# A rebuilt preparation stage ahead of an eight-head attention loop: load order, a joined score and value product, and the output bias

## What was changed

Loads: the vector constants are split, and their first part, the weights fc_t, fp and the rest are queued in this order on one queue; fc_t leaves ScalarE's queue, and both weights leave the ring for memory of their own. The warm-up has 18 products in place of 12. Layer norm: ScalarE normalises half of the tokens of each part. Scores and values: the weights of heads 0 and 1 are made before the scores, and one product per token block with 144 columns gives the scores of all heads and the values of head 0. The biases of key and query are summed and go in with the maximum, read straight from PSUM. VectorE takes the second half of h0_t and of the query row's ReLU from ScalarE; the broadcast of the query weight goes to GpSimd. The values of head 1 come ahead of job 0 and the weights of heads 2 to 7 near its end. The output bias is summed over the heads by VectorE after head 1, closed by two products inside job 3, and added to y after head 4; y starts as a plain ReLU by ScalarE. VectorE adds heads 0 and 1 before it fills the tiles of heads 2 and 3, not after.

```diff
-WARM_UP = 12
+WARM_UP = 18
...
+        w_all = sb("w_all", [P, KQ + H * D])
+        w_kq, w_val = w_all[:, 0:KQ], w_all[:, KQ:].rearrange("p (h d) -> p h d", h=H)
+        kq_sum_rep = sb("kq_sum_rep", [P, P])
+        b_sum = sb("b_sum", [P, H])
+        qk_b_sum = sb("qk_b_sum", [P, 1])
...
-        q0_shift = sb("q0_shift", [P, 1])
+        q_shift = sb("q_shift", [P, H])
+        fp_acc = sb("fp_acc", [P, D])
...
-        wval_ps = bank_pair(0)
-        q0_ps = bank_pair(2)
-        w_kq_ps, bias_ps = banks[:, 5, 3 * P:3 * P + 2 * H], banks[:, 3, 0:2 * H]
+        q0_ps = bank_pair(1)
+        w_kq_ps, bias_ps = banks[:, 5, 3 * P:3 * P + KQ], banks[:, 4, 0:H]
         kq_cols = w_kq_ps.rearrange("p (i h) -> p h i", i=2)
-        bout_ps = banks[:, 4, 0:D]
-        kq_ps = banks[:, 4, 0:T * 2 * H].rearrange("p (t h) -> p t h", t=T)
-        kt_ps, km_ps, rt_ps = banks[0:H, 5, 0:P], banks[:, 5, P:P + H], banks[0:H * T, 5, 2 * P:3 * P]
+        w_first_ps = banks[:, 0, 0:2 * D]
+        kt_ps, km_ps = banks[0:H, 0, 2 * P:3 * P], banks[:, 0, 3 * P:3 * P + H]
+        kqv_ps = banks[:, 3:6, 0:3 * (KQ + D)].rearrange("p b (k c) -> p b k c", k=3)
+        rt_ps = banks[0:H * T, 5, 3 * P:4 * P]
+        w_rest_ps, bout_ps = slot_b[:, 0:(H - 2) * D], slot_b[:, (H - 2) * D:(H - 1) * D]
...
+        def first_values(t):
+            return kqv_ps[:, t // 3, t % 3, KQ:]
...
-            sp.dma_start(vecs[:, :], vecs_in).then_inc(vecs_loaded, 16)
+            sp.dma_start(vecs[:, 0:VEC_FIRST], vecs_in[:, 0:VEC_FIRST]).then_inc(vecs_loaded[0], 16)
+            sp.dma_start(fc_t.rearrange("p h i -> p (h i)"), fc_t_in).then_inc(fc_loaded, 16)
             sp.dma_start(fp.rearrange("p h d -> p (h d)"), fp_in).then_inc(fp_loaded, 16)
+            sp.dma_start(vecs[:, VEC_FIRST:], vecs_in[:, VEC_FIRST:]).then_inc(vecs_loaded[1], 16)
             for i in range(T // 2):
...
-
+            pool.wait_ge(w_kq_ready, 1)
+            pool.tensor_scalar(wq_rep[:, :], ones[:, :], w_kq[:, H:H + 1], None, ALU.mult).then_inc(wq_rep_ready, 1)
+            pool.wait_ge(vecs_loaded[0], 16)
+            pool.tensor_scalar(bn_tmp[:, :, 0], bn[:, :, 3], EPS, None, ALU.add).then_inc(bn_step, 1)
             pool.wait_ge(bn_step, 1)
             pool.tensor_tensor(bn_tmp[:, :, 1], bn_tmp[:, :, 0], minus_half[:, 0:2], ALU.pow).then_inc(bn_step, 1)
             rstd(1, 0)
...
-                last = pe.matmul(kq_cols[:, h, :], fc_t[:, h, :], vec("kq_w"), start=True, stop=True)
-            last.then_inc(kq_product, 1)
-
-            def score_biases():
-                pe.matmul(bias_ps[:, 0:H], vec("k_rep"), vec("fcb"), start=True, stop=True)
-                pe.matmul(bias_ps[:, H:2 * H], vec("q_rep"), vec("fcb"), start=True, stop=True).then_inc(bias_product, 1)
-
-            def value_weights(part):
-                pe.wait_ge(fp_loaded, 16)
-                for h in range(*WEIGHT_PARTS[part]):
-                    last = pe.matmul(block(wval_ps, h), fc_t[:, h, :], fp[:, h, :], start=True, stop=True)
-                last.then_inc(w_product, 1)
-
-
-            for part, (a, b) in enumerate(LN_PARTS[0]):
+            def turn_h0(part):
                 pe.wait_ge(ln[0]["s_out"], part + 1)
-                for t in range(a, b):
+                pe.wait_ge(h0_act_ready, part + 1)
+                for t in range(*LN_PARTS[0][part]):
                     last = pe.transpose(block(slot_b, t), h0[:, t, :], ident)
                 last.then_inc(h0_turned, 1)
-            score_biases()
-            value_weights(0)
-            pe.wait_ge(w_kq_ready, 1)
-            for part, (a, b) in enumerate(LN_PARTS[0]):
-                pe.wait_ge(h0_t_ready, part + 1)
-                for t in range(a, b):
-                    last = pe.matmul(kq_ps[:, t, :], block(h0_t, t), w_kq[:, :], start=True, stop=True)
-            last.then_inc(k_scored, 1)
+
+            def score_bias():
+                pe.wait_ge(kq_sum_rep_ready, 1)
+                pe.matmul(bias_ps, kq_sum_rep[:, :], vec("fcb"), start=True, stop=True).then_inc(bias_product, 1)
+
+            def first_value_weights():
+                pe.wait_ge(fp_loaded, 16)
+                for h in range(2):
+                    last = pe.matmul(block(w_first_ps, h), fc_t[:, h, :], fp[:, h, :], start=True, stop=True)
+                last.then_inc(w_product, 1)
+
+            def other_value_weights():
+                pe.wait_ge(values_ready, 2 * T)
+                for h in range(2, H):
+                    last = pe.matmul(block(w_rest_ps, h - 2), fc_t[:, h, :], fp[:, h, :], start=True, stop=True)
+                last.then_inc(w_product, 1)
+
+            def scores_and_values(t):
+                last = pe.matmul(kqv_ps[:, t // 3, t % 3, :], block(h0_t, t), w_all[:, 0:KQ + D], start=True, stop=True)
+                if t in (5, T - 1):
+                    last.then_inc(k_scored, 1)
 
             def head_values(h):
-                if h == 0:
-                    pe.wait_ge(w_val_ready, 1)
-                else:
+                if h > 1:
                     pe.wait_ge(values_ready, T * h)
-                    pe.wait_ge(w_val_ready, 1 if h < WEIGHT_PARTS[0][1] else 2 if h < WEIGHT_PARTS[1][1] else 3)
+                    pe.wait_ge(w_val_ready, 2)
                 for t in range(T):
                     last = pe.matmul(block(slot_b, t), block(h0_t, t), w_val[:, h, :], start=True, stop=True)
...
+            pe.wait_ge(vecs_loaded[0], 16)
+            pe.wait_ge(fc_loaded, 16)
+            for h in range(H):
+                last = pe.matmul(kq_cols[:, h, :], fc_t[:, h, :], vec("kq_w"), start=True, stop=True)
+            last.then_inc(kq_product, 1)
+            turn_h0(0)
+            score_bias()
+            first_value_weights()
+            turn_h0(1)
+            pe.wait_ge(w_kq_ready, 1)
+            pe.wait_ge(w_val_ready, 1)
+            pe.wait_ge(b_sum_ready, 1)
+            for t in range(T):
+                if t % (T // 2) == 0:
+                    pe.wait_ge(h0_t_ready[t // (T // 2)], 1)
+                scores_and_values(t)
+            pe.wait_ge(wq_rep_ready, 1)
             spread_q0(0)
             pe.wait_ge(k_part_ready, 1)
             pe.transpose(kt_ps, k_part[:, :], ident).then_inc(k_part_turned, 1)
@@ -380,21 +402,20 @@
             pe.matmul(km_ps, ones[0:H, :], k_diag[:, :], start=True, stop=True).then_inc(k_max_spread, 1)
             spread_q0(2)
             spread_q0(3)
-            pe.wait_ge(w_val_ready, 1)
-            value_weights(1)
-            value_weights(2)
-            head_values(0)
+            head_values(1)
 
             def turn_query_rows():
                 pe.wait_ge(r_col_ready, 1)
+                pe.wait_ge(values_ready, T)
                 pe.matmul(rt_ps, r_col[:, :, :].rearrange("p h t -> p (h t)"), ident, start=True, stop=True)\
                   .then_inc(r_turned, 1)
 
             def output_bias():
-                pe.wait_ge(fcb_rep_ready, 1)
-                for h in range(H):
-                    last = pe.matmul(bout_ps, fcb_rep[:, h, :], fp[:, h, :], start=(h == 0), stop=(h == H - 1))
-                last.then_inc(bout_product, 1)
+                pe.wait_ge(fp_acc_ready, H)
+                pe.wait_ge(vecs_loaded[1], 16)
+                pe.wait_ge(values_ready, T * 5)
+                pe.matmul(bout_ps, ones[:, :], fp_acc[:, :], start=True, stop=False)
...
 
             for j in range(len(JOBS)):
                 if j == 0:
-                    pe.wait_ge(w_val_ready, 3)
-                    attend(j, {1: [turn_query_rows], 2: [lambda: head_values(1), output_bias]})
+                    attend(j, {2: [turn_query_rows], T - 2: [other_value_weights]})
                     continue
+                if j == 1:
+                    pe.wait_ge(r_turned_read, 1)
+                if j == 4:
+                    pe.wait_ge(b_out_ready, 1)
                 if j + 1 < H:
                     head_values(j + 1)
-                if j == 1:
-                    pe.wait_ge(b_out_ready, 1)
-                    pe.wait_ge(r_turned_read, 1)
-                attend(j, {T - 2: [lambda: turn_h1(0)]} if j == len(JOBS) - 1 else {})
+                attend(j, {5: [output_bias]} if j == 3 else {T - 2: [lambda: turn_h1(0)]} if j == len(JOBS) - 1 else {})
 
 
...
-
+
+            for part, (a, b) in enumerate(LN_PARTS[0]):
+                act.wait_ge(ln_shift_ready, part + 1)
+                for t in range((a + b) // 2, b):
+                    last = act.activation(h0[:, t, :], x_in[:, t, :], ACT.Identity, bias=ln_shift[:, t:t + 1],
+                                          scale=ln[0]["rstd"][:, t:t + 1])
+                last.then_inc(h0_act_ready, 1)
             act.wait_ge(kq_product, 1)
-            copy(w_kq[:, :], w_kq_ps).then_inc(w_kq_ready, 1)
-            for part in range(2):
-                act.wait_ge(h0_turned, part + 1)
-                act.activation(half(h0_t, part), half(slot_b, part), ACT.Relu).then_inc(h0_t_ready, 1)
-
```

(192 more changed lines are left out.)

23 lines of the change are left out of this document (1 added, 22 removed).

## The computation

```python
h = max(layernorm(x), 0)
# first layer, DIM = 128, HEADS = 8, adj: (1024, 1024) of 0 and 1
feat_proj = (h @ fc_w + fc_b).reshape(bs, n, HEADS, dim).transpose(0, 2, 1, 3)
q = feat_proj @ q_w + q_b
k = feat_proj @ k_w + k_b
masked = leaky_relu(q + swap(k) + (1.0 - adj) * NEG, 0.01)
out = softmax(masked) @ feat_proj
out = out.transpose(0, 2, 1, 3).reshape(bs, n, HEADS * dim)
x = x + sigmoid(out @ fp_w + fp_b + h)
...
x = x + second_layer(max(layernorm(x), 0), adj)
```

## The kernel as it stood

| | before |
|---|---|
| time, median of 3 runs | 224.34 us |
| span of the profiled execution, slowest core | 222.3 us (cores 219.8 to 222.3) |
| TensorE busy | 212.2 us, 95% |
| VectorE busy | 160.4 us, 72% |
| ScalarE busy | 69.8 us, 31% |
| share of TensorE in the chain that ended last | 92% |
| line 419, the attention products, in that chain | 51% |

### Profiler output for the unedited kernel

How to read it: one execution, slowest core, us unless ns; L and a number is a source line. 1 busy time by engine, 2 the same in 40 slices (tenths; PEclk the granted TensorE clock), 3 DMA queues, 4 the chain that set the end, 5 groups by cost and what they waited for, 6 DMA issues and landing times.

```text
span 222.3 us, 3680 instructions; the slowest of 8 cores (219.8 to 222.3 us)
## 1 busy us (share of the span) xinstructions
PE 212.2 (95%) x1523; PEld 196.4 (88%) x1523; DVE 160.4 (72%) x294; ACT 69.8 (31%) x141; POOL 7.0 (3%) x15
## 2 busy tenths in 40 slices
PE   8399999999999999999999999999999999999990
PEld 8398999999999999999999999999887878886760
DVE  0721797999989999999474485766562479995464
ACT  2021654034041040040040040000395978843331
POOL 0400000000010000000000000002030000000000
PEclk9855699999999999999999999999999999999998
DMA  5999005911200202020000000000000000000002
GB/s 120 322 321 327 12 6 133 362 60 77 93 4 0 94 3 94 3 94 0 3 1 0 3 0 3 0 0 3 0 3 0 0 0 0 3 0 0 0 1 94
DMA packets 2976, 12.45 MB, mean 56 GB/s; under 512 B 336, under 2 KB 400, under 8 KB 2320
## 3 DMA queue, kind: packets, MB, share of 16 engines
q1 hardware_dynamic: 2592, 11.40, 15.2%
q10 hardware_dynamic: 368, 0.82, 1.4%
HBM read 11.67 MB, written 0.56 MB: 55 GB/s over the span
## 4 chain that ended last, share of the span: by engine, by line
PE 92%; DMA 4%; ACT 2%; DVE 1%; issue 0%; ACTq 0%; DVEq 0%
PE banks L419 51%; PE banks L468 10%; PE banks L363 6%; PE banks L522 6%; PE banks L504 5%; DMA ring<-in_fc_t 4%; PE banks L371 2%; PE banks L492 2%; PE banks L328 2%; PE banks L438 2%; PE banks L353 1%; PE banks L338 1%; ACT values L596 1%; PE banks L345 1%; PE banks L396 1%; PE banks L443 1%
## 5 line engine op out<-in xcount | busy, mean ns | idle before, releaser
L419 PE MATMUL banks<-values,ring 128*128 128x129 f32 x1024 | 116.1, 275 | 0.0
L419 PEld LDWEIGHTS banks<-values,ring 128*128 128x128 f32 x1024 | 115.1, 192 | 0.2 <-issue 0.2
L795 DVE SCALAR_TENSOR_TENSOR ring<-r_row,p_col,adj_t 128x1024 f32<-128x1024 f32 (+2 forms) x80 | 81.5, 1066 | 16.6 <-PE banks L419 15.6
L555 ACT ACTIVATE values<-v_col 128x8 f32<-128x8 f32 x8 | 1.7, 218 | 81.3 <-PE banks L363 81.3
L814 DVE SCALAR_TENSOR_TENSOR y<-banks,rden,y 128x128 f32<-128x128 f32 x64 | 17.5, 344 | 0.4
L596 ACT ACTIVATE values<-banks,v_col 128x128 f32<-128x128 f32 x64 | 17.3, 380 | 0.0
L363 PE MATMUL banks<-w_val,h_t 128*128 128x128 f32 x128 | 15.6, 275 | 0.0
L363 PEld LDWEIGHTS banks<-w_val,h_t 128*128 128x128 f32 x128 | 14.9, 192 | 0.0
L468 PE MATMUL banks<-conv_hi 128*128 128x512 f32 x34 | 13.8, 405 | 0.0
L468 PE MATMUL banks<-conv_hi,conv_lo 128*128 128x512 f32 x34 | 13.4, 394 | 0.0
L468 PE MATMUL banks<-conv_lo,conv_hi 128*128 128x512 f32 x30 | 11.8, 395 | 0.0
(11 more groups left out here) (145 smaller groups left out, 207.3 us busy)
## 6 DMA issues: line engine op xcount, KB each, us to landing
adj_t<-in_adj_t SPq DMA_DIRECT2D x4, 1024.0 KB, 15.5
r_row<-r_rows SPq DMA_DIRECT2D x7, 512.0 KB, 3.6
layer<-in_raw SPq DMA_DIRECT2D x1, 1472.0 KB, 11.4
ring<-in_fc_t ACTq DMA_DIRECT2D x1, 512.0 KB, 8.5
ring<-in_fp SPq DMA_DIRECT2D x1, 512.0 KB, 9.2
out_t<-ring SPq DMA_DIRECT2D x2, 256.0 KB, 2.0
late<-in_late SPq DMA_DIRECT2D x1, 368.0 KB, 11.7
vecs<-in_vecs SPq DMA_DIRECT2D x1, 336.0 KB, 7.9
```

The lines of the kernel that those rows point to most:

```text
L419: last = pe.matmul(o_block(j, i), block(scores, first + i), values[h % 2][:, t, :], start=(t == 0 and i % 3 == 0), stop=(t == T - 1), skip ...
L555: return act.activation(dst, src, ACT.Copy)
L795: dve.scalar_tensor_tensor(out=ring[:, tile_slot(j, t), cols], in0=r_row[h % R_ROWS][:, cols], scalar=p_col[:, t, h:h + 1], in1=adj_t[:, t ...
```

## Forecast, written ahead of the run

TensorE was taken to bound the kernel from the first attention product on. 224.3 us less 2.5 (work after the start) and 3.8 (start of the tiles) gave about 218; predicted 218.0 us, range 214.5 to 221.0.

## On the chip

Faster: a run takes 3.3% less time than it did.

The kernel after the change takes 216.49 us (median of 4 runs, 216.39 to 216.66) against 224.3 us: a ratio of 0.9665, 95% interval 0.9642 to 0.9689, 7.8 us less. The profiled execution has a span of 214.6 us against 222.3, 7.7 us less.

The account below looks back on a forecast made before the run.

Parts of the forecast that it names:

- Work after the start: From the first tile to the end of head 0: 3.6 us removed, 1.8 added, 0.7 earlier start; about 2.5 us less.
- Small products at full clock: Before the tiles: six more warm-up products fill most of the gap, so the 16 small products take about 1.8 us less.
- An earlier fc_t: Loads at the kernel's start: with less queued ahead of it, fc_t lands about 1 us earlier.
- The start of the tiles: Everything before the tiles, which started at 26.45 us: they start 3 to 4 us earlier net, entered as 3.8 us.
- the charge of 0.5 to 0.9 us for two early weights and wider score products: Before the tiles: two weights made before the scores and wider score products cost 0.5 to 0.9 us.
- denser products may lift the clock before the chain ends, for another 1 to 2 us: Chain from scores to tiles, 6.75 us: clock may rise before its end instead of after 26 us, saving 1 to 2 us.
- The way to the other side: If removed products had lifted the clock at 26 us, head 0 loses some 4 us: about 225.5 us; chance of slower 0.03.
- VectorE's extra sums in slack: After the start of the tiles: VectorE's extra sums, about 4 us, fall into slack later.

## Looking back

### Why the prediction was right, and where a step was off

The forecast was 218.0 us, between 214.5 and 221.0, faster with 0.94. The change took the kernel from 224.3 to 216.49 us (ratio 0.9665, interval 0.9642 to 0.9689).

**The main cause, as the runs show it.** About two thirds of the gain is an earlier start of the score tiles, 21.22 us instead of 26.45 on the slowest core, and most of that, 4.3 of 5.23 us, is TensorE's granted clock. TensorE worked at 0.50 from 9 to 26 us before; after the change it is at 1.00 on three cores until the attention products are well under way and beyond, and on the slowest for all but 3 to 4 us. The 4.3 us are 1.65 in the small products, 1.03 from them to the scores and 1.66 from the end of the scores to the tiles; 0.84 of the rest is the earlier landing of fc_t. At half clock the new kernel needs as long for each of these steps as the old one: 3.54 and 2.88 us on the slowest core with 12 warm-up products, 6.92 us on two cores with the joined product taken apart, where cores at full clock took 5.21.

Two parts hold the clock up together. The longer warm-up bridges the wait for the first weights: with 12 warm-up products put back the changed kernel took 219.16 us, 2.7 us more. The joined product of 144 columns brings the clock back when it has fallen, 0.3 to 3.3 us after it begins on all 11 cores where that can be seen, while with 16-column scores in its place it took 6.9 to 10.1 us on 35 cores of the other kernels. With it taken apart again into 16-column scores and separate values the kernel took about 218.2 us (ratio to before 0.9743, interval 0.9717 to 0.9768), 1.7 us more, with two of its slow cores at half clock for some 10 us, while cores that kept the clock took 211.7 to 212.6 us, no more than with the joined product. The other third is work taken from TensorE inside head 0 and between the first tile and the first product.

**Work after the start (forecast 2.5 us net): right in its sum.** Head 0 was to lose the values of head 1 and most of the output bias, 3.6 us, gain 12 weight products and the small new bias, 1.8 us, and start 0.7 us sooner after the first tile. Measured: 2.42 us inside head 0 and 0.50 us ahead of it, less 0.45 us for the new bias in job 3, 2.5 us in all. A run of the old kernel with 4 instead of 16 bias instructions was 1.37 us faster (0.9940, interval 0.9920 to 0.9960), close to 12 times the 0.112 us of one: what leaves this stretch comes off the time.

**Small products at full clock (forecast 1.8 us): right in size.** They took 1.92 us instead of 3.57, 1.65 us less.

**An earlier fc_t (forecast 1 us): right as a landing, not shown as a gain of its own.** The products that need it start 0.84 us earlier on the slowest core (8.87 against 9.71 us). The new load order alone in the old kernel took 223.43 and 224.28 us against 223.95. On its slowest core fc_t came at 9.28 us, the clock had fallen, and nothing else was won, though the median core started 1.06 us earlier. With 18 warm-up products beside it the ratio was 0.9867 (0.9785 to 0.9950), with those products alone 0.9945 (0.9924 to 0.9967); the intervals overlap, so how much the load order adds is open.

**The start of the tiles (forecast 3 to 4 us, the middle 3.8): mis-sized, it was 5.23.** (The middles of its four terms add up to 3.6, not 3.8.) The term that was off is the charge of 0.5 to 0.9 us for two early weights and wider score products. The stretch that holds them, from the end of the small products to the end of the scores, did not get longer but 1.08 us shorter: 5.23 us instead of 6.31. At half clock the added work costs 0.13 us: with 12 warm-up products the stretch took 6.44 us on the slowest core (2.88 us up to the scores as before, and 3.56 us for 16 instructions of 144 columns against 3.43 for 16 of 16 columns). And part of it now ran at full clock, which the forecast gave to the small products and to the end of the chain, but not to the stretch between them. The term "denser products may lift the clock before the chain ends, for another 1 to 2 us" came true and was well sized: the clock was back by 16 us on the slowest core, and from the end of the scores to the tiles it took 5.20 us instead of 6.86.

**The way to the other side did not come.** It said that the products taken away were those that had lifted the clock at 26 us, so that head 0 would start at half speed. Where the clock fell early, on three cores, it was back between 14 and 15.5 us, while the joined products ran. A trace of that way is there: on cores 4 and 7, which had kept the clock until then, it fell after 20 us, around the start of head 0, and the first 32 attention instructions took 5.45 us instead of 3.81. Neither was the slowest core. The price named for it, some 4 us for half of the tiles, has no row behind it: half of head 0's 128 products, at 0.112 us more for each, would be 7.2 us.

**VectorE's extra sums in slack: right.** Over the 24 us that hold the bias sum TensorE was busy 24.00 us, with VectorE busy for 23.61 of them.

The spans of the cores differ by their clock and by their loads. In the kernel after, the two cores that kept 1.00 nearly throughout (0.997) took 212.2 us, the slowest two, at 0.989 and 0.987, took 214.6. These two lost the clock for 3 to 4 us and had also started their small products last, at 8.87 and 8.88 us against 7.80; a core that lost it first, at 11 us, but had started at 7.98 us took 213.7.

The Trainium skill, "TensorE: Matmul & The Clock Gate", Part 1, says that the throttled state is the default and activity releases it, and that the moment varies from run to run because the chip's observation runs free of the kernel. For the moment, this case's traces agree from core to core: in one execution of the same program the clock fell at 11 to 12 us on three cores and not before 20 us on five. A throttled start is not in them: on the slowest cores of both kernels the clock reads 1.00 from the start of the span, before TensorE's first product at 0.98 us.

### What to carry to other kernels

Ahead of a loop bound by TensorE, read the clock of every core in short stretches before pricing a chain: the price of each product halves or doubles with it, and the slowest core sets the time. Bridge the wait for the first load with warm-up products that reach up to its landing, and fold narrow products (16 columns) into a wide one where the operand is shared; at half clock the width was nearly free (3.56 against 3.43 us), at full clock it cost little (2.20 against 1.93). Move work out of the stretch where TensorE has no idle time into one where it waits, and measure warm-up, loads and product shapes together as well as alone: in the old kernel the longer warm-up gave 1.1 us and the load order none that showed, both together about 3 us; in the new one the warm-up is worth 2.7 us.

### What the runs showed of the hardware that was not expected

The clock fell with TensorE nearly always busy. With the joined product taken apart, core 1 (windows of that core) kept 1.00 through a stretch without any idle time, then lost it near 15.8 us, behind the 16-column scores and with 0.24 us of idle time in the stretch, and stayed at 0.50 while busy throughout:

```profile
13.00:15.00 2.00, 2.00 (x16) 1.63 (x15) 0.83 (x4) 0.00 (x0) 0.45 (x1) 1.00 0.99 311
15.00:17.00 2.00, 1.76 (x7) 1.30 (x7) 0.92 (x6) 0.00 (x0) 0.00 (x0) 0.69 1.04 324
17.00:20.00 3.00, 3.00 (x12) 2.65 (x11) 1.91 (x3) 1.38 (x4) 0.00 (x0) 0.50 0.99 336
```

Short gaps go with it too. In the profiled execution of the kernel after, the cores whose clock fell at 11 to 12 us are the three that had waited longest between warm-up and the first weights (1.24, 1.73 and 2.04 us); the five with 1.08 us or less, or none, kept it. That is a pattern of one execution, not a tested rule: in the kernel with the product taken apart a core with 0.86 us fell at 16 us and one with 0.90 us never did.

The timeline of two cores of the kernel after, core 0 and then core 4, shows what the fall at the start of head 0 costs:

```profile
20.24 3.81 PE L440 MATMUL banks<-values,ring 128*128 128x129 f32 x32 [1.93 <-DVE ring L833]
...
20.72 5.45 PE L440 MATMUL banks<-values,ring 128*128 128x129 f32 x32 [1.93 <-DVE ring L833]
```

Both waited 1.93 us; only the second lost the clock, and 1.64 us with it.
